# Experts' weights applied to the gates by ScalarE, gate times up as one VectorE operation

**Trace summary.** How to read it: one execution, slowest core, us unless ns; L and a number is a source line. 1 busy time by engine, 2 the same in 40 slices (tenths; PEclk the granted TensorE clock), 3 DMA queues, 4 the chain that set the end, 5 groups by cost and what they waited for, 6 DMA issues and landing times.

```text
span 193.5 us, 2835 instructions
## 1 busy us (share of the span) xinstructions
PE 165.7 (86%) x940; PEld 140.7 (73%) x940; DVE 151.4 (78%) x280; ACT 119.8 (62%) x242; POOL 136.8 (71%) x130
## 2 busy tenths in 40 slices
PE   7789999974619796997799789699996999989994
PEld 7658986863419785886688578489875899878883
DVE  0688998999999289899989889979899997264411
ACT  3359489999971647956664697744739942261320
POOL 1265899839999999889999979999999460200000
PEclk9997899575556999999999999969999999999999
DMA  5905999399540605500403730000010000010000
GB/s 156 329 24 156 389 430 415 112 413 428 208 190 0 218 0 176 234 29 14 203 3 81 264 142 0 2 3 0 0 56 3 0 0 0 3 54 0 0 21 33
DMA packets 6797, 23.18 MB, mean 120 GB/s; under 512 B 1144, under 2 KB 4096, under 8 KB 4736
## 3 DMA queue, kind: packets, MB, share of 16 engines
q1 hardware_dynamic: 5168, 21.69, 30.0%
q10 hardware_dynamic: 1616, 1.33, 2.2%
HBM read 21.84 MB, written 1.18 MB: 119 GB/s over the span
## 4 chain that ended last, share of the span: by engine, by line
POOL 35%; PE 27%; DVE 15%; issue 10%; ACT 6%; DMA 5%; SPq 0%; POOLq 0%; DVEq 0%
POOL dbu L354 23%; PE wb L1025 5%; POOL ch L364 5%; POOL wlo L374 5%; DVE hps L653 4%; DVE conv_h L653 4%; PE wb L964 3%; PE wb L966 3%; PE wb L965 3%; DMA conv_h<-in_conv_w_t 3%; PE yb L912 2%; ACT dab L469 2%; DVE raw_gs L774 2%; DMA b_rows<-bc_hbm 2%; PE yb L1025 2%
## 5 line engine op out<-in xcount | busy, mean ns | idle before, releaser
L354 POOL TENSOR_TENSOR dbu<-du,b_rows 128x512 f32<-128x512 f32 x62 | 78.0, 1278 | 2.7 <-DMA b_rows<-bc_hbm 2.5
L469 ACT ACTIVATE dab<-delta,a_neg 128x255 f32<-128x255 f32 x128 | 54.3, 464 | 29.3 <-DVE conv_h L653 20.0
L912 PE MATMUL yb<-consts_sb,ch 128*128 128x128 f32 x256 | 42.2, 305 | 7.1 <-DVE ch L674 4.0
L912 PEld LDWEIGHTS yb<-consts_sb,ch 128*128 128x128 f32 x256 | 35.3, 159 | 13.8 <-DVE ch L674 6.5
L653 DVE TENSOR_TENSOR_SCAN hps<-dab,dbu 128x512 f32<-128x512 f32 x34 | 41.7, 1225 | 3.9 <-ACT dab L469 1.4
L364 POOL TENSOR_TENSOR ch<-conv_h,c_rows 128x512 f32<-128x512 f32 x28 | 35.9, 1282 | 6.7 <-DVE conv_h L653 6.7
L653 DVE TENSOR_TENSOR_SCAN conv_h<-dab,dbu 128x512 f32<-128x512 f32 x30 | 36.4, 1213 | 0.3 <-DVE dbu L687 0.2
L964 PE MATMUL wb<-whi,ctx_hi 128*128 128x512 f32 x56 | 24.1, 430 | 5.2 <-ACT raw_gs L515 5.1
L1025 PE MATMUL wb<-down_sb,raw_gs 128*128 128x256 f32 x112 | 27.7, 396 | 0.0
L674 DVE TENSOR_TENSOR ch<-hps,c_rows 128x512 f32<-128x512 f32 x34 | 23.5, 692 | 1.2
L1025 PEld LDWEIGHTS wb<-down_sb,raw_gs 128*128 128x128 f32 x112 | 21.5, 201 | 2.7
(11 more groups left out here) (145 smaller groups left out, 234.4 us busy)
## 6 DMA issues: line engine op xcount, KB each, us to landing
b_rows<-bc_hbm SPq DMA_DIRECT2D x7, 1024.0 KB, 5.4
c_rows<-bc_hbm SPq DMA_DIRECT2D x7, 1024.0 KB, 4.7
raw_gs<-in_w_gate_up SPq DMA_DIRECT2D x1, 2048.0 KB, 13.0
x_sb<-in_x ACTq DMA_DIRECT2D x1, 1024.0 KB, 8.4
down_sb<-in_w_down SPq DMA_DIRECT2D x1, 1024.0 KB, 16.8
out<-x_sb SPq DMA_DIRECT2D x3, 256.0 KB, 2.3
conv_h<-in_conv_w_t SPq DMA_DIRECT2D x1, 512.0 KB, 5.0
b_rows<-bc_hbm SPq DMA_DIRECT2D x1, 512.0 KB, 6.4
```

Of the source, the lines that this page charges most:

```text
L354: gp.tensor_tensor(halves(dbu[:, g % RING, :]), du[:, b % 2, :, :], row_of(b_rows, b, n), ALU.mult)\
L469: last = act.activation(dst[:, c, 1:L], delta[:, b, c, 1:L], ACT.Exp, scale=a_neg[:, c, n:n + 1])
L912: return pe.matmul(yb[:, o:o + P], src[:, c, t * P:(t + 1) * P], ident, start=False, stop=stop, is_transpose=True)
```

**Starting point.**

| | us |
|---|---|
| median of 3 runs (195.2 to 199.6) | 197.11 |
| the profiled execution | 195.29 |
| its span in the profile | 193.5 |
| TensorE busy | 165.7 |
| VectorE busy | 151.4 |
| GpSimd busy | 136.8 |
| ScalarE busy | 119.8 |

**Reference program.**

```python
gate = jnp.einsum('bted,edf->btef', dispatched, gate_proj)   # 8 experts, F = 128
up = jnp.einsum('bted,edf->btef', dispatched, up_proj)
act = jax.nn.silu(gate) * up
expert_out = jnp.einsum('btef,efd->bted', act, down_proj)
return jnp.einsum('bted,bte->btd', expert_out, combine_weights)
```

**Change tried.** For each quarter of batches 1 to 3 ScalarE multiplies the gates by the experts' weights in place, four operations of 128x128 in SBUF, issued after the decay at states 9 to 12. VectorE waits for that and multiplies the quarter by ups in one operation of 128x512.

```diff
+            def weigh(b, q):
+
+                t, half = q // HALVES, q % HALVES
+                act.wait_ge(w_ready, b + 1)
+                act.wait_ge(w_read[bank_of(f"g{q}", b)], nth(f"g{q}", b) + 1)
+                for e in range(QE):
+                    cols_e, ex = slice(e * F, (e + 1) * F), half * QE + e
+                    last = act.activation(gs[:, q, cols_e], gs[:, q, cols_e], ACT.Identity, scale=wt[:, t, ex:ex + 1])
+                last.then_inc(gw_ready, 1)
...
                         act.preload_act_table_set(EXP_SET)
+                    if ffn and 9 <= n < 9 + NQ:
+                        weigh(b - 1, n - 9)
                     if ffn and n in (13, 14):
                         hidden_out(b - 1, n - 13)
...
             def hidden(b, q):
-                k, kg = bank_of(f"u{q}", b), bank_of(f"g{q}", b)
-                dve.wait_ge(w_read[kg], nth(f"g{q}", b) + 1)
+                k = bank_of(f"u{q}", b)
+                dve.wait_ge(gw_ready, NQ * b + q + 1)
                 dve.wait_ge(w_full[k], nth(f"u{q}", b) + 1)
-                weighed(wb[k], q).then_inc(w_read[k], 1)
+                dve.tensor_tensor(gs[:, q, :], wb[k][:, :], gs[:, q, :], ALU.mult).then_inc(w_read[k], 1)
```

More of the change, by code:

```diff
@@ L208, in mamba_moe_program @@
                                                              sem("esc_ready"), sem("w_ready"))
-        gs_ready, hid_ready, hidt_ready = sem("gs_ready"), sem("hid_ready"), sem("hidt_ready")
+        gs_ready, gw_ready, hid_ready, hidt_ready = sem("gs_ready"), sem("gw_ready"), sem("hid_ready"), sem("hidt_ready")
         fve_ready, fshift_ready, eps_ready = sem("fve_ready"), sem("fshift_ready"), sem("eps_ready")
```

**Effect.** Run time went up by 2.6%.

The changed kernel is slower: 201.0 us (median of 4 runs, 199.37 to 201.75) against 196.16 us for the kernel before in the same comparison, ratio 1.0259, interval 1.0212 to 1.0305. Measured a second time on one chip with the experiments it took 200.03 us against 195.51 us, ratio 1.0207, interval 1.0145 to 1.0269, which reaches to both sides of 2%. Ratios are taken over the fast executions of both kernels and are not quotients of the medians.

A forecast was written before the change was run, and what follows sets the result against it. It took VectorE to set the pace in batch 1 and GpSimd's chain in batch 2; losses of 1.7, 0.8 and 1.5 us (batch 3, TensorE held back) sum to 4.0 on 197.11, giving 201.0 us, range 197.8 to 205.0.

The forecast's parts named there:

- The named mechanism: Batches 1 to 3: VectorE, in order, waits with its product for ScalarE's first quarter; scan 12 starts 2.0 us late.
- VectorE saves 4.9 us by a product of 0.69 us in place of 1.10 us: States 11 to 15, batches 1 to 3: one operation replaces a quarter's four weighings, twelve times, 4.9 us less for VectorE.
- The first product waits and scan 12 is 2.0 us late: After ScalarE's gate burst: one decay, then the first quarter; scan 12 starts at 118.65, not 116.65.
- The pitch of 0.35 us for one operation of ScalarE: ScalarE's new 128x128 operations: about 0.35 us each, about 1.4 us a quarter, estimated from eight and 256 columns.
- ScalarE needs 2.27 us a state, so the delay isn't won back before the batch ends: After the first quarter: ScalarE's 0.87 + 1.4 = 2.27 us a state against VectorE's former 2.15 us keeps the delay.
- Batch 1 costs 1.7 us as VectorE sets the pace: Batch 1, VectorE setting the pace: about 1.7 us of the delay reach the end.
- Batch 2 costs 0.8 us behind GpSimd's queue: Batch 2: GpSimd gets scan 12 at 119.87, would have taken it at 119.11; 0.8 us lost.
- Batch 3 costs 1.5 us by the late scan 15 and the late copies: Batch 3: late scan 15 and late copies of turned hidden values, behind ScalarE's weighings, hold TensorE about 1.5 us.
- The stated way to no slowdown: ScalarE operation only 0.25 us, state pitch 1.9 us, VectorE regains 0.25 us a state: 197 us; within 2% had 0.46.

The follow-up runs named there:

- ScalarE's load alone: Kernel before plus four 128x128 ScalarE operations into an unread tile beside states 9 to 12 of batches 1 to 3; 197.89 us, ratio 1.0129.
- batch 3 as before: Changed kernel, but in batch 3 ScalarE has no new work and VectorE weighs as in the kernel before; 197.17 us, ratio 1.0101.

**Why the prediction was right.**

The forecast was 201.0 us, slower by 4.0 us in sum; measured were 201.0 us (ratio 1.0259) and in a second comparison 200.03 us (ratio 1.0207, interval 1.0145 to 1.0269). Slower was the likeliest outcome in the forecast by a little only, 0.49 against 0.46 for within 2%. The named mechanism, VectorE waiting for ScalarE, is the one that the runs show; not every term of the sum was right.

The main cause of the outcome is where the new work stands in ScalarE's queue. ScalarE comes out of its burst of SiLUs at the moment when VectorE wants its first product, and first has to do one decay and four weighings (the products of four gate blocks with the experts' weights). VectorE idles for 2.65 us in front of its first product in each of three batches, and the scan of state 12, right behind that product, starts 1.76 us late. With only that first quarter moved to ScalarE (12 operations, not 48) the kernel took 199.93 us, as slow as with all of them (200.03 us beside it, 195.51 us before). With the other three quarters moved and the first left to VectorE it took 196.17 us against 195.44 us. No run puts the first quarter's weighings at another place in ScalarE's order; that the place costs, and not something else about this quarter, is read from the traces. Point by point:

- **VectorE saves 4.9 us by a product of 0.69 us in place of 1.10 us: right as work, and nothing at the end.** The product took 688 ns, and late in batch 1, where VectorE waits for nothing, scans follow after 1.72 us in place of 2.15 us. VectorE's busy time fell by 3.6 us over the whole kernel, less than 4.9 us, as some of the removed work had overlapped the scans' ends. But VectorE idles 8.8 us ahead of the twelve products, where it had idled 1.4 us.
- **The first product waits and scan 12 is 2.0 us late: right, 1.76 us.** The decay took 0.81 us and not 0.87 us, the quarter 1.30 us up to the product's start and not 1.4 us, and the scan started 0.61 us into the product and not 0.69 us. The pitch of 0.35 us for one operation of ScalarE, estimated from 8 and from 256 columns, was too long: four took 1.17 us from the first to the next decay, 0.29 us each, at 387 ns for one. The row of 256 columns (593 ns) reads two per-partition operands, the new operation one. The decay, 255 columns with one such operand at 464 ns, was the nearer row; a straight line from it to 291 ns at 8 columns gives an estimate of 375 ns at 128. The Trainium skill, ScalarE: Activation LUTs, What ACT_TABLE_LOAD costs, gives about 280 ns + 0.833 ns for each column for an ACTIVATE with one per-partition operand, and an overlap of about 93 ns between neighbours. As an estimate from these figures that would be 387 ns and 0.29 us here; the trace agrees with both (387 ns, 0.29 us).
- **ScalarE needs 2.27 us a state, so the delay isn't won back before the batch ends: this step failed.** ScalarE took 1.97 us a state (118.56 to 120.53 us), less than VectorE's old 2.15 us. VectorE won back 0.54 us in three states: in batch 2 scan 12 is 1.77 us later than before, relative to the batch's scan 11, and scan 15 1.23 us. What the step was to show held in the main, as two thirds of the delay are left at the end.
- **Batch 1 costs 1.7 us as VectorE sets the pace: 1.28 us.** VectorE won back 0.44 us by scan 13, which is 1.28 us late, and more by scan 15, only 0.43 us late. The later gain didn't count, since GpSimd had taken scan 13 by then: it works nearly without a pause from there into the next batch (87.44 to 116.13 us) and carries the 1.28 us on.
- **Batch 2 costs 0.8 us behind GpSimd's queue: right, 0.6 us.** GpSimd had 1.24 us in hand (scan 12 ended at 117.87, its product began at 119.11) and the scan came 1.77 us later.
- **Batch 3 costs 1.5 us by the late scan 15 and the late copies: too small, 2.1 us, and 3.8 us in one profile.** The named copies were the point, but the exact way was not seen: transposing z needs the PSUM bank that ScalarE's copy of hidden quarter 0 empties, and TensorE, in order, stands until then (1.09 us, after 0.75 us for VectorE's product). With the same 48 operations on ScalarE for nobody, and VectorE as before, the kernel took 197.89 us against 195.51 us, and batch 3 alone lost 2.12 us. With only the first quarter moved there was no such wait for the bank, and batch 3 lost 1.57 us by the late VectorE. With both it lost 2.11 us: the two delays overlap and don't add up. In one of two profiles of the changed kernel TensorE's granted clock was 0.54 for 3 us after these gaps, worth 1.67 us; in the other the clock was 1.00 after the same gaps.

That the total met 201.0 us is luck. The 4.0 us were added to 197.11 us, a median of three executions; with a fourth it is 196.16 us, so by medians the change cost 4.8 us (4.5 us in the second comparison). Errors also cancelled: batches 1 and 2 were forecast at 2.5 us and cost 1.9 us, batch 3 at 1.5 us and cost 2.1 us in one profile, which makes 4.0 us both times; in the other profile the three batches cost 5.7 us. With the change kept out of batch 3 the kernel took 197.17 us against 195.44 us.

The stated way to no slowdown, an operation of 0.25 us and a state of 1.9 us on VectorE, half happened: the operation had a pitch of 0.29 us, and the states came at 1.97 us. But only 0.54 us of the 1.77 us was regained in batch 2, and the copies alone, late at this pitch, cost 2.1 us in batch 3.

**What to carry to other kernels.**

When work goes from a busy engine to one with idle time, ask where in the receiving engine's order it lands, and not only how much idle time there is in sum: here 12 operations behind a burst cost as much as 48 (4.4 and 4.5 us). The remaining quarters, moved without the first, cost 0.7 us; their results were ready about when they were wanted (the longest wait was 0.75 us), and still nothing was gained. Even work that nobody waits for delays what stands behind it in the queue, here a copy that frees a PSUM bank (2.4 us for 48 operations). A queue that is full behind the late step (GpSimd in batch 1) keeps the delay even if the late engine catches up.

**What the runs showed of the hardware.**

- Four ACTIVATEs of 128x128 from SBUF to SBUF with a per-partition scale take 387 ns each and follow each other at 0.29 us.
- The same program with the same gaps on TensorE, 0.75 us and 1.09 us, and the same busy time in the 3 us that hold them (1.32 and 1.31 us), ran at a granted clock of 0.54 for 3 us after them in one execution and at 1.00 in another. 0.54 is nearly all at 1.2 GHz, 1.00 is 2.4 GHz.
- With ScalarE's load alone TensorE waited 2.51, 2.84 and 2.02 us for the bank in the three batches of one profile, and the granted clock of the next 3 us was 0.53, 0.66 and 1.00. A fall doesn't always cost time: with batch 3 as before the clock was 0.52 from 90 to 93 us, and batch 1 lost 1.28 us, as it did at 1.00 there. The Trainium skill, TensorE: Matmul & The Clock Gate, What's actually happening, has the clock's change depend on when matmuls fall within a counting that runs freely beside the kernel, so that it varies between runs of one kernel. The two profiles of the changed kernel agree, as they differ after the same gaps in the clock alone; they don't show the cause.
